# ScalarE copies the next batch's turned rows ahead of the queries' high part, and rows and context are loaded ahead of the weights

**Trace summary.** One profiled execution on the slowest core, in us unless ns is written; L12 is line 12 of the kernel. 1 busy time (PEld: TensorE's weight loads), 2 busy tenths in 40 slices (PEclk: granted clock), 3 DMA queues, 4 the chain that ended last, 5 costly groups with the idle time before them and its releaser, 6 DMA issues. The chain is left out here.

```text
span 2806.5 us, 46401 instructions
## 1 busy us (share of the span) xinstructions
PE 2377.4 (85%) x15767; PEld 1591.2 (57%) x15845; DVE 1937.4 (69%) x3658; ACT 1582.9 (56%) x2855; POOL 922.8 (33%) x1004
## 2 busy tenths in 40 slices
PE   1899999999999576499999957689999659999998
PEld 0676776776776353233333323355555548888886
DVE  5877877877876585488888736577777266666664
ACT  2777777777776232177777701156666344544543
POOL 2445445445444111101111111012333324454453
PEclk9999999999999777789999968889999869999999
DMA  4000000000000683333333112232221244454542
GB/s 100 16 1 16 16 1 16 16 1 9 1 2 1 165 245 123 125 112 115 91 101 110 34 43 71 86 88 66 75 70 57 76 122 145 148 143 149 152 137 59
DMA packets 178451, 217.78 MB, mean 78 GB/s; under 512 B 45343, under 2 KB 123424, under 8 KB 178240
## 3 DMA queue, kind: packets, MB, share of 16 engines
q1 hardware_dynamic: 162560, 181.16, 21.0%
q0 software_dynamic: 15680, 33.88, 4.9%
HBM read 156.16 MB, written 64.55 MB: 79 GB/s over the span
## 5 line engine op out<-in xcount | busy, mean ns | idle before, releaser
L349 POOL TENSOR_SCALAR l_row_probs<-l_row_probs,l_sums_inv 128x384 f32<-128x384 f32 (+2 forms) x384 | 374.1, 989 | 442.7 <-DVE l_sums_inv L471 442.7
L1080 DVE TENSOR_REDUCE l_maxes<-l_ps 128x2 fp32r<-128x1024 f32 x256 | 311.3, 1221 | 65.6 <-PE l_ps L958 62.4
L1133 ACT ACTIVATE l_probs<-l_ps 128x1024 f32<-128x1024 f32 x256 | 258.1, 1022 | 92.1 <-PE l_ps L997 91.7
L575 ACT ACTIVATE l_row_probs<-l_ps,l_minus_max 128x512 f32<-128x512 f32 (+3 forms) x512 | 262.3, 531 | 0.9 <-DVE l_minus_max L454 0.9
L1080 DVE TENSOR_REDUCE sa_maxes<-sa_ps 128x2 fp32r<-128x1024 f32 (+3 forms) x256 | 203.9, 820 | 80.4 <-PE sa_ps L966 80.3
L694 PE MATMUL l_ps<-l_K,l_Q 128*128 128x256 f32 (+2 forms) x1024 | 253.4, 367 | 0.1
L454 DVE TENSOR_REDUCE l_minus_max<-l_ps 128x1 f32<-128x512 f32 (+3 forms) x512 | 213.4, 473 | 0.5 <-PE l_ps L696 0.5
L1133 ACT ACTIVATE sa_probs<-sa_ps 128x1024 f32<-128x1024 f32 (+1 forms) x192 | 165.8, 879 | 82.7 <-PE sa_ps L1006 82.7
L694 PEld LDWEIGHTS l_ps<-l_K,l_Q 128*128 128x128 f32 x1024 | 164.6, 191 | 24.8 <-issue 0.3
L710 PE MATMUL l_ps<-ident,l_row_probs 128*128 128x128 f32 x1280 | 164.3, 275 | 1.7 <-POOL l_row_probs L349 1.5
L2533 ACT ACTIVATE X<-ex_ps 128x512 f32<-128x512 f32 x114 | 68.3, 599 | 165.5 <-PE ex_ps L2475 165.4
(11 more groups left out here) (368 smaller groups left out, 5806.9 us busy)
## 6 DMA issues: line engine op xcount, KB each, us to landing
ex_raw<-in_L_ffn_w_dram SPq DMA_DIRECT2D x171, 256.0 KB, 3.6
l_QS<-l_q SPq DMA_DIRECT2D x192, 64.0 KB, 2.2
l_KS<-l_k SPq DMA_DIRECT2D x192, 64.0 KB, 2.2
sa_QS<-sa_q SPq DMA_DIRECT2D x192, 64.0 KB, 2.2
l_v<-kv_V SPq DMA_DIRECT2D x8, 1024.0 KB, 4.3
l_V<-l_v SPq DMA_DIRECT2D x32, 256.0 KB, 2.6
sa_KS<-sa_k SPq DMA_DIRECT2D x192, 32.0 KB, 1.9
X<-in_x_dram SPq DMA_DIRECT2D x8, 512.0 KB, 5.0
```

Source lines behind the costliest of these rows:

```text
L349: pool.tensor_scalar(part, part, sums_inv[:, n % 2, qt:qt + 1], None, ALU.mult).then_inc(scaled, 1)
L575: act.activation(row_probs[:, n % 2, to:to + w], ps[:, at:at + w], ACT.Exp, bias=minus_max[:, n % 2, qt:qt + 1], accum_out=sums[:, n % 2, ...
L1080: dve.tensor_reduce(self.maxes[:, n % 3, slot:slot + HALF + 1:HALF], ps[:, to:to + 2 * BANK].rearrange("p (e m) -> p e m", e=2)[:, :, off: ...
L1133: act.activation(self.probs[:, n % 4, :, to:to + w], ps[:, at:at + 2 * BANK].rearrange("p (e m) -> p e m", e=2)[:, :, 0:w], ACT.Exp, scale ...
```

**Old kernel.**

| what | value |
| --- | --- |
| time, median of 3 | 2805.38 us |
| the profiled execution: its own time, its span | 2808.24 us, 2806.5 us |
| busy: TensorE, VectorE, ScalarE, GpSimd | 2377.4, 1937.4, 1582.9, 922.8 us |
| 0 to 54 us: TensorE, VectorE, ScalarE busy | 0.68, 35.79, 11.89 us |
| 1640 to 1828 us: TensorE, VectorE, ScalarE busy | 124.47, 108.70, 27.68 us |
| 1640 to 1828 us: granted TensorE clock | 0.79 |

**Computes.**

```python
# first block: rows and weights rounded to fp8
xn = layernorm(x)
q = einsum('bpm,hmd->bphd', fp8_round(xn),  fp8_round(W_Q)) + b_Q      # 16 heads of 64
k = einsum('bpm,hmd->bphd', fp8_round(ctx), fp8_round(W_K)) + b_K
v = einsum('bpm,hmd->bphd', fp8_round(ctx), fp8_round(W_V)) + b_V
x = x + causal_attention(q, k, v) @ W_O + b_O
...
# last block: projections with rotary positions, 16 query heads and 4 key heads of 16
y = rmsnorm(layernorm(x), g1)
q, k, v = y @ wq, y @ wk, y @ wv
q = q * cos + rotate_half(q) * sin
k = k * cos + rotate_half(k) * sin
```

**Modification.** In the rotary projections ScalarE copies the turned rows of batch 0 ahead of the loop, and those of batch i + 1 inside round i, behind the values and ahead of `q_hi`. In the first phase, rows and context are loaded ahead of the weights, the weights come in the order V, Q, K, VectorE prepares rows and context of batch 0 ahead of all weights, and TensorE and ScalarE do the work on batch 0 as soon as its operands are there. VectorE's functions for rows and context are moved up without change.

```diff
@@ first phase, sync @@
-            for n, w in enumerate((W_Q, W_K, W_V)):
+            sp.dma_start(rows_of(X, 0, 0, TT).rearrange("p (t d) -> p t d", t=TT),
+                         x[0].rearrange("(t p) d -> p t d", p=P)).then_inc(x_ld[0], 16)
+            sp.dma_start(ctx_in[:, :].rearrange("p (t d) -> p t d", t=TT),
+                         ctx[0].rearrange("(t p) d -> p t d", p=P)).then_inc(ctx_ld, 16)
+            for n, w in enumerate((W_V, W_Q, W_K)):
                 if n >= 2:
                     sp.wait_ge(wts_ready, n - 1)
...
-                if n == 0:
-                    sp.dma_start(rows_of(X, 0, 0, TT).rearrange("p (t d) -> p t d", t=TT),
-                                 x[0].rearrange("(t p) d -> p t d", p=P)).then_inc(x_ld[0], 16)
...
@@ first phase, vector @@
+            statistics(0)
+            for stage_of_ctx in stages_of_batch[:stages_of_batch.index(statistics)]:
+                stage_of_ctx(0)
+            normalise(0)
+            x_low(0)
+            x_wide(0)
+
+            dve.wait_ge(xn_ready, 1)
+            dve.wait_ge(ctxb_ready, 1)
             setup = Steps(dve, sem("setup"))
-            for n, w in enumerate((wq, wk, wv)):
+            for n, w in enumerate((wv, wq, wk)):
...
-            for stage_of_batch in stages_of_batch:
-                if stage_of_batch:
-                    stage_of_batch(0)
@@ first phase, scalar @@
-            for n in range(3):
-                act.wait_ge(stage_ld[n % 2], 32 * (n // 2 + 1))
-                if n:
-
-                    act.wait_ge(wts_ready, n)
-                act.activation(mag, stages[n % 2], ACT.Abs).then_inc(size_ready, 1)
-                if n:
-                    w = (wq, wk)[n - 1]
-                    act.activation(w[:, :, :, 1, :].rearrange("p c h d -> p (c h) d"),
-                                   w[:, :, :, 0, :].rearrange("p c h d -> p (c h) d"), ACT.Copy).then_inc(doubled, 1)
-            act.wait_ge(wts_ld, 16 * 8)
-            act.wait_ge(wts_ready, 3)
-            act.wait_ge(tables_ready, 3)
-            act.preload_act_table_set("natural_log_exp_and_others")
...
+            def size(n):
+                act.wait_ge(stage_ld[n % 2], 32 * (n // 2 + 1))
+                if n:
+
+                    act.wait_ge(wts_ready, n)
+                act.activation(mag, stages[n % 2], ACT.Abs).then_inc(size_ready, 1)
+
+            def double(n):
+                act.wait_ge(wts_ready, n + 1)
+                w = (wq, wk)[n - 1]
+                act.activation(w[:, :, :, 1, :].rearrange("p c h d -> p (c h) d"),
+                               w[:, :, :, 0, :].rearrange("p c h d -> p (c h) d"), ACT.Copy).then_inc(doubled, 1)
+
+            size(0)
             copy_x(0)
             copy_ctx(0)
+            size(1)
             for u in range(8):
                 take_v(0, u)
+            size(2)
+            double(1)
+            double(2)
+            act.wait_ge(wts_ld, 16 * 8)
+            act.wait_ge(tables_ready, 3)
+            act.preload_act_table_set("natural_log_exp_and_others")
@@ first phase, tensor @@
-            pe.wait_ge(wts_ready, 3)
-            pe.wait_ge(doubled, 2)
-            pe.wait_ge(tables_ready, 3)
-            pe.wait_ge(wts_ld, 16 * 8)
...
             turn_ctx(0)
             pe.wait_ge(ctxT_ready, 1)
+            pe.wait_ge(wts_ready, 1)
             for u in range(8):
...
                 project_v(0, u)
+            pe.wait_ge(doubled, 2)
+            pe.wait_ge(tables_ready, 3)
+            pe.wait_ge(wts_ld, 16 * 8)
@@ rotary projections, scalar @@
-            with act.Fori(0, B) as i:
+            def copy_x(i):
                 act.wait_ge(x_turned, nth(i, x_turned, 1))
                 for c in range(DC):
                     ins = act.activation(xT[:, c * S:(c + 1) * S], ps[:, TURNED + c * S:TURNED + (c + 1) * S],
                                          ACT.Copy, scale=gain[:, c:c + 1])
                 ins.then_inc(xT_ready, 1)
 
+            def body(i, has_next):
...
                 ins.then_inc(v_ready, 1)
+                if has_next:
+                    copy_x(i + 1)
                 act.wait_ge(q_ready, nth(i, q_ready, 1))
                 act.activation(q_hi[:, :], q_cos[:, :], ACT.Copy).then_inc(hi_ready, 1)
+
+            copy_x(0)
+            pipeline(act, B, body)
```

More of the change, by code:

```diff
@@ L300, in _ @@
                                  w[:, c * P:(c + 1) * P, :].rearrange("h p d -> p h d")).then_inc(stage_ld[n % 2], 16)
-                if n == 0:
-                    sp.dma_start(rows_of(X, 0, 0, TT).rearrange("p (t d) -> p t d", t=TT),
-                                 x[0].rearrange("(t p) d -> p t d", p=P)).then_inc(x_ld[0], 16)
[L304 to L309, removed]
+            for i in range(1, B):
+                sp.dma_start(rows_of(X, i, 0, TT).rearrange("p (t d) -> p t d", t=TT),
+                             x[i].rearrange("(t p) d -> p t d", p=P)).then_inc(x_ld[i], 16)
+                sp.wait_ge(ctxb_ready, i)
                 sp.dma_start(ctx_in[:, :].rearrange("p (t d) -> p t d", t=TT),
@@ L365, in _ @@
         def _(dve):
-            setup = Steps(dve, sem("setup"))
-            for n, w in enumerate((wq, wk, wv)):
[L368 to L385, removed]
             step = Steps(dve, dve_steps)
@@ L441, in _ @@
                                normalise, x_low, x_wide)
-            for stage_of_batch in stages_of_batch:
-                if stage_of_batch:
-                    stage_of_batch(0)
+            statistics(0)
[6 more added lines that the diff above has]
+            dve.wait_ge(ctxb_ready, 1)
+            setup = Steps(dve, sem("setup"))
+            for n, w in enumerate((wv, wq, wk)):
+                dve.wait_ge(stage_ld[n % 2], 32 * (n // 2 + 1))
+                src = [a for a in (stages[n % 2], t8[:, :], h8[:, :], mag, big[:, :], m16[:, :])]
+                if n:
+                    src = [a.rearrange("p (c h d) -> p (c h) d", c=DC, h=H) for a in src]
+                    dst = w[:, :, :, 0, :].rearrange("p c h d -> p (c h) d")
+                else:
+                    dst = w[:, :, :].rearrange("p c n -> p (c n)")
+                fp8_parts(dve, setup, *src[:3])
+                dve.wait_ge(size_ready, n + 1)
+                fp8_join(dve, setup, dst, *src[1:])
+                setup.wait()
+                if n == 1:
+                    setup(dve.tensor_scalar(dst, dst, DH0 ** -0.5, None, ALU.mult))
+                    setup.wait()
+                dve.sem_inc(wts_ready, 1)
+            dve.wait_ge(wts_ld, 16 * 8)
+            dve.tensor_scalar(bq[:, :], bq[:, :], DH0 ** -0.5, None, ALU.mult).then_inc(tables_ready, 1)
             def row_max(n):
```

**Estimate beforehand.** A serial loop of turning, copy, key projection and VectorE's work bounds the rotary round; VectorE's work bounds the preparation. 24 + 11 = 35 us, 2805.4 - 35 = 2770 us, 8 times in 10 between 2762 and 2779.

**Outcome.** The edit saved 1.2% of the run time.

| what | before | after |
| --- | --- | --- |
| time, median | 2805.64 us (4 runs) | 2772.14 us (4 runs, 2771.1 to 2775.51) |
| ratio of after to before | | 0.9879, 95% interval 0.9863 to 0.9895 |
| the profiled execution: own time, span | 2808.24, 2806.5 us | 2775.51, 2773.7 us |
| busy: TensorE, VectorE, ScalarE | 2377.4, 1937.4, 1582.9 us | 2377.8, 1941.1, 1583.5 us |

The kernel is 33.5 us faster by the medians, and 32.8 us by the spans of the two traces. VectorE's busy time even grew by 3.7 us; what shrank is idle time.

The account below looks back on a forecast made before the run.

Parts of the forecast that it names:

- 24 us gained in the rotary projections: Rotary projections: with the copy ahead, the key projection starts 3.4 us earlier in seven rounds, 7 x 3.4 = 24 us.
- 11 in the preparation of the first phase: First phase: query projection starts 12 us earlier, about 1 us is given back, 11 us gained.
- the round would gain no more than VectorE's idle time: Rotary rounds: VectorE's 3.44 us idle vanishes, then its own work limits too; nothing more gained, even with TensorE's clock up.
- the preparation gains by hiding turning and values: First-phase preparation: turning and values, 9 us, hide behind VectorE's work on the query and key weights.
- about 50 us: First phase: the first query projection starts at about 50 us, 12 us earlier than before.
- 26 us for the weights: First phase, VectorE: 28 us on the weights less a wait of 2 us for W_K.
- forecast 22: First phase: VectorE starts earlier and has rows and context done by about 22 us.
- What was given back at the start of the heads: Start of heads: ScalarE's table load behind the key weights' second copy and TensorE's prior idling give back about 1 us.
- The strongest way to the other side: Heads: altered rhythm holds TensorE's clock at half longer, costing over 45 us, time near 2815 us; chance of slower 0.02.

**Why the time fell by 33 us, and where the prediction was right and wrong.**

The forecast was 2770 us, 24 us gained in the rotary projections and 11 in the preparation of the first phase. The measured median is 2772.14 us, 33.5 us below the 2805.64 us of before. Mechanism and size were both right in the main; the errors are of 1 to 2 us each.

**The main cause is the place of one copy on ScalarE.** Before, the copy of the next batch's turned rows stood behind the queries' high part and began 3.40 us after the turning had ended (1734.29 to 1737.69 us), while TensorE and VectorE both waited for it; after, it begins 0.03 us behind the turning. With this part alone the kernel took 2783.24 us beside 2807.89 us, ratio 0.9911 (0.9894 to 0.9927), and the phase shrank by 24.3 us in the trace. The term was 7 x 3.4 = 24 us; with both parts the trace shows 23.9 us. The two ScalarE instructions of one round before, the second waiting only for its turn:

```profile
1736.73 1.06 ACT L1858 ACTIVATE rp_q_hi<-rp_q_cos 128x1024 fp32r<-128x1024 f32 x1 [3.74 <-DVE rp_q_cos L1910]
1737.69 1.25 ACT L1843 ACTIVATE rp_xT<-rp_ps,rp_gain 128x512 f32<-128x512 f32 x2
```

**That the round would gain no more than VectorE's idle time was right.** The forecast held that VectorE's own work would limit the round, even where TensorE's clock stays up. In the kernel after the first interval between two key rotations has the key projection at the full clock (1.93 us for its first part) and is 17.05 us long; the later ones have it at the lower clock (3.44 to 3.67 us) and are 17.1 to 17.3 us long, one of 18.17 us aside. Two of these key projections:

```profile
1664.38 1.93 PE L1827 MATMUL rp_ps<-rp_xT,rp_wk 128*64 128x512 f32 x4 [1.36 <-ACT rp_xT L1853]
...
1682.12 3.67 PE L1827 MATMUL rp_ps<-rp_xT,rp_wk 128*64 128x512 f32 x4 [1.35 <-ACT rp_xT L1853]
```

With the projection by the turned key weights left out, the interval stayed at 17.0 us. With 1.2 us of VectorE's work left out it fell to 15.9 us where the clock was up, and stayed at 17.1 where it was not. So VectorE's own work needs 17.0 us a round at either clock, and at the lower clock the path through TensorE is as long. The two limits happen to end together, and whoever shortens one alone gets next to nothing in most rounds.

**That the preparation gains by hiding turning and values was right.** With loads and VectorE's order changed but TensorE still waiting for all weights, the first query projection started at 61.41 us, 0.9 us ahead of the 62.27 us of before; with the waits moved as well it started at 51.72 us. The forecast of 9 us hidden compares with the 9.7 us between these two kernels.

**The start of the query projection was put too early by 1.7 us**: "about 50 us" was 51.72. The term that was mis-sized is the "26 us for the weights" on VectorE. VectorE began them at 22.44 us (forecast 22) and needed 27.3 us, to 49.76 us. The start was near the forecast for another reason than the one given: VectorE had finished rows and context at 21.49 us and waited 0.95 us for the value weights, whose load now stands behind those of rows and context. The missing 1.3 us of the rounding are three operations on the value weights that took 1.68, 1.75 and 1.56 us instead of 1.23 each, because GpSimd's addition of the bias now fell on them; with that addition held back they took 1.23 us again and the query projection started at 50.48 us. The forecast moved VectorE's work forward and took its durations along, without asking what GpSimd does at the new time. The Trainium skill, page "SBUF — State Buffer", section "SBUF: two separate sides", says that GpSimd shares one pair of ports with VectorE, that a VectorE instruction needs the pair in a two-port mode or, against a GpSimd instruction that reads SBUF, with two inputs there, and that the instruction that comes later waits until the earlier one has ended. No run here shows in which mode the three operations ran. The traces agree with such turns:

```profile
22.44 1.68 DVE L173 TENSOR_SCALAR l_t<-l_stage 128x2048 fp8e4<-128x2048 f32 x1 [0.95 <-DMA l_stage<-in_L_xattn_W_V_dram]
23.00 1.71 POOL L339 TENSOR_TENSOR X<-X,l_bo 128x256 f32<-128x256 f32 x1
24.05 1.75 DVE L174 TENSOR_SCALAR l_h<-l_stage 128x2048 fp8e4<-128x2048 f32 x1
24.66 1.71 POOL L339 TENSOR_TENSOR X<-X,l_bo 128x256 f32<-128x256 f32 x1
25.90 1.56 DVE L181 TENSOR_SCALAR l_m<-l_row_probs 128x2048 uint16<-128x2048 f32 x1
```

The second and the third VectorE operation end 1.09 us after the addition that was running when they began (25.80 after 24.71, 27.46 after 26.37 us), and the two long additions end 0.6 us after the VectorE operation that was running when they began (24.71 after 24.12, 26.37 after 25.80 us). Both sides got longer: GpSimd's four additions took 4.74 us together instead of 2.77.

**What was given back at the start of the heads was 1.5 us, not 1, and one of its two causes had next to no part.** The query projection came 10.55 us earlier, the first copy of a head pair 9.1. The forecast named ScalarE's table load and an idle TensorE. After 12.52 us without work TensorE ran the first 8.7 us of the heads at a granted clock of 0.50, the lower level, and its first query and key projections took 1.03 and 1.01 us instead of 0.59. With unused matmuls in that gap the clock over the same stretch was 0.74, and the first copy of a head pair came at 83.7 us instead of 84.8, although the table load still held the first query copy at 53.05 us. In the kernel after the load ended 0.2 us behind the query projection and cost no more than that. The size given back also depends on where the clock falls without any gap: from the first query projection to the first copy of a head pair it was 31.6 us in the trace of the kernel before, but 32.6 us in a second trace with the same first phase, where the clock fell during the first key projection (0.78 us instead of 0.59).

**The strongest way to the other side did not come.** The forecast feared that the altered rhythm would keep TensorE at the lower clock for longer stretches of the heads, at a price of over 45 us that it worked out from no row. From the first copy of a head pair to the last, the granted clock rounds to 1.00 before and after, and the stretch took 812.7 and 812.6 us.

**What stays open.** Between 934 and 1054 us, in a phase that the change does not touch, the trace shows 119.8 instead of 119.2 us from the first to the last context copy. That need not come from the change: over all eight traces, with the same instructions there, this stretch takes 119.2 to 121.3 us. One interval of the rotary rounds is 18.17 us long: there TensorE waited 2.13 us for the normalised rows, and turned them in 1.81 us instead of 1.09, and VectorE then waited 1.07 us for the key projection. The rotary part alone has the same long interval (18.15 us). Why the clock falls in that place and not a round earlier was not tried.

Together: 24 + 11 was forecast, 23.9 + 8.5 was found at the end of the rotary phase, and 0.4 us more from there to the end of the trace.

**What to carry to other kernels.**

When an engine's stream has an instruction for the next round standing behind one for the present round, look at when the operand of each is ready: here the operand that came first was served last, and the order alone cost 3.4 us in each of seven rounds, on an engine that was busy for a seventh of the phase. Before you count on more than that, look at the waits of the other engines in the same round. An engine that waits 3.44 us, as VectorE did here, limits the gain to that.

Moving loads to the front gains little while the consumer still waits for all of them: move the waits to the first instruction that needs each operand. Here the loads and VectorE's order alone brought the heads 0.9 us forward, and with the waits moved 10.55 us. And when work is moved in time, price it with the neighbours that it will have there, GpSimd's instructions for VectorE and the idle time ahead of it for TensorE.

**What the runs showed of the hardware.**

- VectorE's operations from 128x2048 float32 values to fp8 or uint16 took 1.23 us by themselves and 1.56 to 1.75 us while GpSimd added 128x256 float32 tiles; each such addition took 0.72 us by itself and up to 1.71 us beside VectorE. The cost lay on both engines, and the ends of the instructions show them taking turns.
- A VectorE operation from 128x1024 float32 values to fp8 took 2.38 us in the kernel after, beside GpSimd's filling of a 128x2048 tile (2.28 us); in the kernel before, where they ran apart, they took 0.69 and 1.87 us. No run separates the two, and the time lost did not show: VectorE still had 0.95 us to wait for the value weights.
- In the rounds of the rotary phase the same four matmuls of the key projection took 1.93 us or 3.5 us, with the same 1.36 us of idle time ahead of them. In most rounds TensorE fell to the lower level for these four matmuls alone, the turning ahead of them (1.09 us) and the second part of the projection behind them (1.88 us) being at the full one, although it was busy for 104.25 us of the 120 us from 1660 to 1780 us.
